# Expert tiles of 128 rows with the tokens as the stationary operand, and keys of the last attention made inside the expert loop

### What is the reference?

```python
h = relu(einsum('bsd,edh->ebsh', x, W1) + b1[:, None, None, :])
y = einsum('ebsh,ehd->ebsd', h, W2) + b2[:, None, None, :]
out = einsum('ebsd,bse->bsd', y, gate)
```

### What does the change do?

It has three parts. In the diff below, the first `one_block` is PE's, the second ACT's, the third DVE's.

**1. Tiles of 128 rows.** `up_rows` takes the 128 tokens stationary and 512 columns of W1 moving, in two halves: 12 matmuls of 512 columns where there were 48 of 128 columns. The result lies with tokens on partitions, so b1 is a row: SP loads it broadcast over the partitions (`b1row`, 512 KB, once a tile), DVE adds it (`bias_rows`), PE transposes the sum (`turn_hidden`, 8 transposes in two groups of 4), ACT applies Relu and rounds in one instruction of 512 columns out of PSUM, and DVE makes the low part with one instruction that does max and subtract. The tile has 2 units instead of 4. The last two `down` of the 512-row tile ahead are moved into `one_block`, between these steps, and `y` of the 128-row tile goes to bank 7. The row of b2 has four buffers instead of two.

**2. Turned rows ahead of weights.** In the 512-row tile ahead, DVE runs `turned_lo` before the last pieces of the following tile's weights, not after them. ACT and DVE halve W1 of the 256-row tile at the start of `one_block`.

**3. Keys of the last attention.** ACT and DVE make `kh` and `kl` during the last expert tile. They lie where `raw_odd` lay. W_r, W_k and W_v, whose buffer now holds `b1row` meanwhile, are loaded during the last tile instead of the second. The last tile's y goes to `s.rows`, SP no longer waits for its store before the barrier, and POOL waits for it before the first gather.

```diff
-        units = [max(4, s.HC * z // 512) for z in s.SIZES]
+        units = [s.HC * z // 512 for z in s.SIZES]
...
+    def before_ones(self):
+
+        return self.kind == 0 and self.lead != 0 and self.following().kind == 2
...
+                if tile.kind == 2:
+                    sp.dma_start(b1row[:, :], b1[ds(e, 1), :].rearrange("e h -> (e h)").partition_broadcast(P)
+                                 ).then_inc(b1_loaded, 16)
                 if tile.lead is None:
-                    sp.wait_ge(y_done, tile.j - 1)
+                    sp.wait_ge(y_done, tile.j - (1 if tile.kind == 0 else 2))
...
+                if tile.is_last():
+                    sp.wait_ge(biased, 2 * s.COUNTS[2])
                     for n, w in enumerate((W_r, W_k, W_v)):
                         sp.dma_start(s.wraw[:, n], w.rearrange("(c p) e -> p c e", p=P)
                                      ).then_inc(s.later_loaded, 16)
-                if tile.is_last():
                     sp.wait_ge(y_done, MT)
                     sp.dma_start(expert_out[ds(tile.row, tile.size), :].rearrange("(s p) d -> p s d", p=P),
-                                 y[:, tile.parity, 0:tile.parts]).then_inc(last_stored, 16)
-                    sp.wait_ge(last_stored, 16)
+                                 y_rows(tile, 0, tile.parts)).then_inc(s.last_stored, 16)
...
+            def up_rows(tile, half):
+
+                u, cols = tile.parity, slice(half * 512, (half + 1) * 512)
+                pe.wait_ge(w1_lo, NQ * tile.j + 2 * half + 2)
+                for c in range(DC):
+                    mm = three(ps[:, half, :], xTh[:, c, 0:P], xTl[:, c, 0:P], w1h[:, u, c, cols], w1l[:, u, c, cols],
+                               c == 0, c == DC - 1)
+                mm.then_inc(rows_up, 1)
+
+            def turn_hidden(tile, half):
+
+                pe.wait_ge(biased, 2 * tile.of_kind + half + 1)
+                if half:
+                    pe.wait_ge(h_lo, tile.unit)
+                for n in range(4):
+                    mm = pe.transpose(ps[:, 2 + half, n * P:(n + 1) * P], h32[:, half, n * P:(n + 1) * P], s.ident[:, :])
+                mm.then_inc(up_mm, 1)
+
+            def one_block(tile):
+
+                big = tile.preceding()
+                up_rows(tile, 0)
+                up_rows(tile, 1)
+                down(big, 6)
+                turn_hidden(tile, 0)
+                turn_hidden(tile, 1)
+                turn_rows(tile.following())
+                down(big, 7).then_inc(down_mm, 1)
+                down(tile, 0)
+                down(tile, 1).then_inc(down_mm, 1)
...
+            def one_block(tile):
+
+                later = tile.following()
+                for q in range(NQ):
+                    split(later, q)
+                for half in range(2):
+                    act.wait_ge(up_mm, tile.unit + half + 1)
+                    act.activation(hh[:, half, :], ps[:, 2 + half, :], ACT.Relu).then_inc(h_hi, 1)
+                turned_hi(later)
...
+            def bias_rows(tile, half):
+
+                dve.wait_ge(rows_up, 2 * tile.of_kind + half + 1)
+                if half == 0:
+                    dve.wait_ge(b1_loaded, 16 * tile.of_kind + 16)
+                V.tensor_tensor(h32[:, half, :], ps[:, half, :], b1row[:, half * 512:(half + 1) * 512], ALU.add
+                                ).then_inc(biased, 1)
+
+            def one_block(tile):
+
+                later = tile.following()
+                for q in range(3):
+                    split1(later, q)
+                bias_rows(tile, 0)
+                split1(later, 3)
+                bias_rows(tile, 1)
+                for half in range(2):
+                    dve.wait_ge(h_hi, tile.unit + half + 1)
+                    V.scalar_tensor_tensor(hl[:, half, :], ps[:, 2 + half, :], 0.0, hh[:, half, :].bitcast(F32),
+                                           ALU.max, ALU.subtract).then_inc(h_lo, 1)
+                turned_lo(later)
+                add_bias(tile.preceding())
+                split2(later, 0)
+                split2(later, 1)
+                add_bias(tile)
...
+                    if tile.before_ones() and w == 7:
+                        turned_lo(later)
                     if big and w >= 4:
                         split1(later, w - 4)
...
+            pool.wait_ge(s.last_stored, 16)
             gather(pool, s, expert_out, 0, 0)
```

More of the change, by code:

```diff
@@ L885, in __init__ @@
             self.unit, self.parity = lead * units[0], lead % 2
+            self.relu = self.unit
             self.pairs_before, self.big_before = lead // 2, lead // 2
@@ L897, in __init__ @@
             self.big_before = 1 + pair
-        assert all(u % 4 == 0 for u in units)
+        assert units == [8, 4, 2]
         self.size, self.units = s.SIZES[self.kind], units[self.kind]
@@ L903, in __init__ @@
         self.table = s.FIRST_TILE[self.kind] + self.of_kind
+        self.b2_slot = (lead if lead is not None else turn) if self.kind == 0 else 1 + self.kind
+        self.b2_before = self.pairs_before if self.kind == 0 else self.of_kind
+        if self.kind == 0 and lead is None:
+            self.b2_before = 1 + pair
     def is_first(self):
@@ L933, in expert_tiles, with experts @@
         body(ExpertTile(s, (rounds // 2, n)))
-def experts(nc, s, W1, W2, b2, W_qkv, W_r, W_k, W_v, dispatched, expert_out):
+def experts(nc, s, W1, W2, b1, b2, W_qkv, W_r, W_k, W_v, dispatched, expert_out):
     D, DC, E, H, HC, MT = s.D, s.DC, s.E, s.H, s.HC, s.MT
@@ L1058, in down @@
             def down(tile, w):
-                if w == 0 and not tile.is_first():
+                if w == 0 and not tile.is_first() and tile.kind != 2:
                     pe.wait_ge(y_done, tile.j)
@@ L1077, in body @@
-                for w in range(ahead):
+                if tile.kind == 2:
+                    one_block(tile)
+                    return
+                for w in range(4):
                     up(tile, w)
-                for w in range(ahead, tile.units):
-                    down(tile, w - ahead)
+                for w in range(4, tile.units):
+                    down(tile, w - 4)
                     up(tile, w)
                 if not tile.is_last():
+                    if tile.kind == 1:
+                        pe.wait_ge(y_done, tile.j)
@@ L1083, in body @@
                     turn_rows(tile.following())
-                for w in range(tile.units - ahead, tile.units):
+                rest = range(tile.units - 4, tile.units - (2 if tile.before_ones() else 0))
+                for w in rest:
                     mm = down(tile, w)
-                mm.then_inc(down_mm, 1)
+                if not tile.before_ones():
+                    mm.then_inc(down_mm, 1)
             turn_rows(ExpertTile(s, None, 0))
@@ L1133, in body @@
                         turned_hi(later)
-                        if tile.units == 4:
+                        if tile.kind == 1:
                             split(later, 2)
@@ L1206, in body @@
                 if later is not None:
-                    turned_lo(later)
+                    if not tile.before_ones():
+                        turned_lo(later)
                     if not big:
@@ L1210, in body @@
                         split1(later, 3)
-                add_bias(tile)
-                if tile.kind == 2 and later is not None:
-                    split2(later, 0)
-                    split2(later, 1)
+                if not tile.before_ones():
+                    add_bias(tile)
             expert_tiles(dve, s, body)
@@ L1713, in turned_hi @@
                                ).then_inc(pT_hi, 1)
-            for half in range(2):
-                at = slice(half * 512, (half + 1) * 512)
-                act.activation(kh[:, :, at], s.xnT_last[:, :, at], ACT.Copy).then_inc(kh_ready, 1)
             act.wait_ge(weights_turned, 1)
```

85 lines of the change are left out of this document (57 added, 28 removed).

### What does the profiler show before the change?

One profiled execution on the slowest core, in us unless ns is written; L12 is line 12 of the kernel. 1 busy time (PEld: TensorE's weight loads), 2 busy tenths in 40 slices (PEclk: granted clock), 3 DMA queues, 4 the chain that ended last, 5 costly groups with the idle time before them and its releaser, 6 DMA issues. The chain is left out here.

```text
span 997.1 us, 16810 instructions
## 1 busy us (share of the span) xinstructions
PE 880.7 (88%) x5871; PEld 795.7 (80%) x5871; DVE 669.1 (67%) x1287; ACT 537.8 (54%) x995; POOL 183.3 (18%) x198
## 2 busy tenths in 40 slices
PE   4897210999899999999999999999787999999998
PEld 3686110888799999999999999999687787988877
DVE  7785000554667777787877778786476979889774
ACT  3632000433555657565665756565437857778681
POOL 1004774000000000000000000000601616154202
PEclk9999555999999999999999999999999999999999
DMA  8772445000743637456664846651300203021101
GB/s 272 267 228 90 153 154 194 1 1 1 252 149 122 214 131 259 151 203 208 205 203 139 258 142 205 225 196 33 100 12 9 77 1 101 27 74 53 43 1 43
DMA packets 92576, 129.54 MB, mean 130 GB/s; under 512 B 8464, under 2 KB 78544, under 8 KB 92528
## 3 DMA queue, kind: packets, MB, share of 16 engines
q1 hardware_dynamic: 83728, 103.08, 31.3%
q0 software_dynamic: 8800, 25.83, 8.3%
HBM read 93.50 MB, written 35.39 MB: 129 GB/s over the span
## 5 line engine op out<-in xcount | busy, mean ns | idle before, releaser
L1120 ACT ACTIVATE h<-ps,b1T 128x512 f32<-128x512 f32 (+2 forms) x232 | 112.7, 517 | 156.0 <-PE ps L1032 155.8
L1030 PE MATMUL ps<-w2h,hh 128*128 128x256 f32 x568 | 162.9, 287 | 0.0
L1032 PE MATMUL ps<-w2h,hl 128*128 128x256 f32 x568 | 161.0, 283 | 0.0
L1031 PE MATMUL ps<-w2l,hh 128*128 128x256 f32 x568 | 160.9, 283 | 0.0
L1030 PE MATMUL ps<-xTh,w1h 128*128 128x512 f32 (+2 forms) x464 | 149.9, 323 | 2.4 <-DVE xTl L1164 2.4
L1031 PE MATMUL ps<-xTl,w1h 128*128 128x512 f32 (+2 forms) x464 | 150.4, 324 | 0.0
L1032 PE MATMUL ps<-xTh,w1l 128*128 128x512 f32 (+2 forms) x464 | 149.5, 322 | 0.0
L1192 DVE TENSOR_TENSOR hl<-h,hh 128x512 fp32r<-128x512 f32 (+1 forms) x160 | 100.8, 630 | 72.1 <-ACT hh L1124 70.2
L1019 POOL DMA_DIRECT2D expert_out<-y x28 | 20.7, 740 | 503.2 <-DVE y L1180 503.2
L1030 PEld LDWEIGHTS ps<-w2h,hh 128*128 128x128 f32 x568 | 108.9, 192 | 1.9
L1031 PEld LDWEIGHTS ps<-w2l,hh 128*128 128x128 f32 x568 | 108.9, 192 | 1.7
(11 more groups left out here) (294 smaller groups left out, 2149.8 us busy)
## 6 DMA issues: line engine op xcount, KB each, us to landing
raw<-in_L_ffn_W SPq DMA_DIRECT2D x30, 1024.0 KB
raw_odd<-in_L_ffn_W SPq DMA_DIRECT2D x28, 1024.0 KB, 7.2
dispatched<-shared SPq DMA_DIRECT2D x1, 9088.0 KB, 32.2
expert_out<-y POOLq DMA_DIRECT2D x11, 512.0 KB, 4.1
rows<-dispatched SPq DMA_DIRECT2D x20, 256.0 KB, 3.7
xn_rows<-raw SPq DMA_DIRECT2D x4, 1024.0 KB, 5.2
rows<-xn_rows SPq DMA_DIRECT2D x32, 128.0 KB
b2row<-in_L_ffn_b SPq DMA_DIRECT2D x29, 128.0 KB, 3.1
```

The source lines that it names most:

```text
L1030: pe.matmul(out, ah, bh, start=start, stop=False, skip_group_check=True)
L1031: pe.matmul(out, ah, bl, start=False, stop=False, skip_group_check=True)
L1032: return pe.matmul(out, al, bh, start=False, stop=stop, skip_group_check=True)
L1120: op = act.activation(h32[:, at, cols], ps[:, slot, cols], ACT.Relu, bias=s.b1T[:, ds(e * HC + w * tile.chunks + n, 1)])
```

### How long did it take before?

| what | us |
|---|---|
| median of 3 runs | 998.14 (997.89 to 999.64) |
| the profiled execution | 998.77 |
| its span, first to last instruction | 997.1 |
| PE busy in the span | 880.7 (88%) |
| DVE busy | 669.1 (67%) |
| ACT busy | 537.8 (54%) |
| POOL busy | 183.3 (18%) |

### What was predicted before the run?

PE bounds the expert stage, busy 100.00 of 100.00 us. Nine 128-row tiles give 12.3 us and the experts' end 2.8, together 15.1 off 998.77, so 983.7, or 983.0 from the median 998.14; range 977.5 to 989.5.

### Did it help?

The edit saved 1.6% of the run time.

The changed kernel takes **983.75 us** (median of 8 runs, 982.47 to 984.74), where 983.0 was predicted. The kernel before, run beside it on the same chips, took 999.93 (8 runs, 997.80 to 1001.88). The ratio is 0.9839, 95% interval 0.9824 to 0.9854: 16 us faster. The record has one more execution of the changed kernel, of 987.89 us, which is not among the eight. The profiled execution took 983.81, span 982.2, so it lies 14.9 us of span under the one that the prediction counted from; side by side the medians lie 16.2 apart.

A forecast was written before the change was run, and what follows sets the result against it.

The forecast's parts named there:

- PE's work in a 128-row tile: Expert stage: PE's instructions in the tile fall from 8.64 to 6.87 us, 1.77 us shorter without waits.
- (a): PE's wait for xT_lo ahead of up_rows: hidden by 0.37 us; in the old place 1.30 too late.
- (b): PE's wait for the two bias additions: first in time by 0.44 us, second holds PE 0.40 us per tile.
- rival 4: Bias addition on DVE is dear, 1016 ns; the tiles gain only 6.3 us, total 989.0; chance 0.14.
- (c): PE's wait for the hidden rows from ACT and DVE ahead of down: hidden by 0.9 us or more.
- (d): Weights of the 256-row tile, halved earlier: landed by 322.1, DVE needs the first piece at 325.89; hidden.
- The end of the experts: Between experts and late attention: store wait 1.8, faster transposes 1.3, keys in last tile minus 0.3; sum 2.8 us.
- rival 2: Late attention: DVE's 4.50 us stand, released by nothing the profile can name, goes away; 978.5 us; chance 0.10.
- rival 1: Late attention's unnamed stand hangs on POOL's gathers; about 0.7 of 2.8 us left, 985.1; chance 0.22 with 6.
- 3: Clock falls in each 128-row tile through added transposes; 999.1 us, no change; chance 0.04.
- 5: Broadcast row of b1 lands late for bias 0; at 30 us landing 32 us lost, 1015; chance 0.05.
- 6: Keys or transposes still waited for at the old place, the experts' end gives nothing; 985.8; counted with rival 1.

The follow-up runs named there:

- run 1: Changed kernel with DVE's second bias addition put ahead of the fourth W1 subtraction of the next tile: 980.7 us, ratio 0.980.
- run 2: Changed kernel with DVE's subtraction of the turned rows put back behind the weights' pieces: 993.4 us, ratio 0.9925.
- run 6: Changed kernel with the last 6 of 16 gathers ahead of the late attention held until DVE has halved its first turned rows: 978.05 us, ratio 0.9789.
- run 9: Changed kernel with the last 6 gathers held and the late attention's keys halved at the start of the last stage again: 980.2 us, ratio 0.9794.
- run 10: Changed kernel with the last 6 gathers held and SP's wait for the last store put back ahead of the barrier: 982.65 us, ratio 0.9817.
- run 11: Changed kernel with second bias addition first, last 6 gathers held, and first-stage scatters in 8 spread groups of 8: 928.28 us, ratio 0.925.
- run 8: Changed kernel with second bias addition first, last 6 gathers held, and scatters spread finer (8, then 4 to 6 per attention step): 930.63 us, ratio 0.9283.
- run 5: Changed kernel with each of the 8 hidden-row transposes of a 128-row tile issued twice: 988.03 us, ratio 0.9893.
- run 3: Changed kernel with SP's wait for the last store put back ahead of the barrier behind the experts: 987.59 us, ratio 0.9861.
- run 4: Changed kernel with the late attention's keys halved at the start of the last stage again: 989.73 us, ratio 0.9884.

### Why was the prediction right or wrong, step by step?

**PE's work in a 128-row tile: right, one term a little small.** Predicted 1.77 us less without waits; run 1 has no wait and gives 43.76 - 42.04 = 1.72. The 12 matmuls took 2.75 (2.74), 12 `down` 1.43 (1.44). The eight transposes were put at 0.80 and take 0.88.

**The waits: right.** (a) no wait for `xT_lo`, and run 2 shows the 1.27 us that its place saves (1.30). (b) no wait at the first bias, one at the second, 0.45 (0.40); the addition lasts 686 ns, so the dear bias of rival 4 is out. The sum of waits in PE's row reads 2.1 us where I wrote 3.6: the column shows half of it. (c) and (d) no wait. So a tile gained 1.27, not 1.37 (8.64 to 7.37 us, where the sign named was 7.2 to 7.3), and nine rounds **11.4** instead of 12.3.

**The end of the experts: the terms right, the whole too small.** Store wait 1.80 (1.8), transposes 1.18 (1.3), keys in the last tile -0.25 (-0.3): 2.7 against 2.8. But the prediction also said that it is wrong if the last stage changes its length by more than 2 us, and it did: 295.8 to 292.2, 3.6 less, of which the transposes are 1.2. **The step that failed** is that everything behind the first product stays as it was. 2.4 us went there. 1.4 of them are the unnamed stand of the earlier trace rows: rival 2 gave it a chance of going away, rival 1 named what it hangs on, and each had half of it. It hangs on the gathers (run 6) and it did not go. PE's stands in this stretch sum to 6.5 us before and 4.8 after by the idle column, so with another schedule around it the unnamed stand cost PE less; this is read from the two traces, and no run takes the stand out of the kernel before. The 1.0 behind it is 0.5 more up to the last attended row, with the clock at 0.62 behind the stand of 4.44 us, and 1.5 less from there on. There, at the end of the attention, PE stood 2.27 us before and 1.24 after, and the clock behind it was 0.74 and 1.00. Windows of the kernel before, of the changed one and of run 6, where PE stood 2.43:

```profile
760.00:765.00 5.00, 3.02 (x10) 2.52 (x11) 4.54 (x11) 4.97 (x7) 0.00 (x0) 0.74 0.00 0
```

```profile
745.00:750.00 5.00, 3.76 (x26) 3.35 (x25) 4.23 (x13) 4.80 (x7) 0.00 (x0) 1.00 0.00 0
```

```profile
743.00:748.00 5.00, 3.55 (x13) 3.16 (x14) 4.54 (x9) 4.69 (x5) 0.00 (x0) 0.72 0.01 3
```

That the low clock costs the 1.5 us fits the stretch from the last attended rows on. It takes 236.2 to 236.4 us in the kernel before and in runs 6 and 9 to 11, where the clock was low behind those rows (0.50 from 762.4 to 765.7 us in the kernel before). It takes 234.7 to 234.9 in the changed kernel and the eight other runs, where the low stretch came ahead of them instead (0.50 from 740.2 to 743.5 in the changed kernel). Runs 8 and 11 have the same code in the last stage and fall on either side, 234.9 and 236.3, so which side it is hangs on the timing and not on an edit. No run changed that pause alone, so this cause is argued from rows.

**What was not in the sum at all:** the profiled execution lost 1.69 us in the first stage, whose code the change doesn't touch (the experts' first turned rows come at 252.93 before and 254.62 after). It covers most of the 2.4 us gained late, and the 0.9 missing in the rounds the rest. That 983.0 came so near is partly luck: these misses have opposite signs, and the prediction took its gain of 15.1 us from 998.14, while beside the changed kernel the kernel before took 999.93 and the gain was 16.2.

**The rivals.** 3 is out (clock at 1.00 from 300 to 715 us, and run 5). 5 is out: the first row of b1 is issued at 294.3 us for a bias addition at 329.38, and the rows land 8.2 us after their issue, 9.8 at worst. 6 is out by runs 3 and 4.

### What carries over to other kernels?

Where PE bounds a stage, its time can be counted from the spacing of starts, instruction by instruction, and the order on VectorE and ScalarE decides whether the count holds: here one subtraction queued ahead of the addition that PE waited for cost 0.45 us in each of nine tiles, and changing the order of the two gave 4 us more. Read stands from the spacing, not from the idle column. And look at engines off the path that issue long trains of indirect DMAs: pauses in the train of scatters gave three times what this change did.

### What did the runs show of the hardware that was not expected?

- While POOL issues indirect DMAs back to back (one each 1.26 us), other engines come to a stand: beside the scatters PE's first stand without a named cause (0.75 us) comes after 11 of them, beside the gathers ACT's of 5.38 us after 14. In the first stage ACT stands 56.5 and 26.0 us, and PE's matmuls come 2.8 us apart and wait for nothing the profile names. ACT's stand ends 2.2 us behind the last gather and 9.3 us behind the last scatter. Groups of 8 scatters with pauses took 52 us off.
- The granted clock behind a stand of PE (means of windows of 1.8 to 5 us): 1.00 after 1.24 and 1.59 us, 0.74 after 2.27 and 0.72 after 2.43, 0.50 to 0.71 after some 3.4, 0.62 after 4.44. The length of the stand does not settle it: behind 2.31 us up to 753.11 in the kernel before the clock stayed at 1.00, and behind 1.74 us up to 739.20 in the changed kernel it was 0.50.
- Transposes of 128x128 float32, 16 in a row, start 0.11 us apart with the clock at 1.00.
- A stand of PE costs 0.2 to 0.3 us more than its idle column says: 0.24 shown and 0.45 lost, 1.27 shown and 1.54 lost.
